# Row statistics taken where rows are made, paired normalisations in one pass, transposes in banks of two blocks

**Profiler page.** How to read it: one execution, slowest core, us unless ns; L and a number is a source line. 1 busy time by engine, 2 the same in 40 slices (tenths; PEclk the granted TensorE clock), 3 DMA queues, 4 the chain that set the end, 5 groups by cost and what they waited for, 6 DMA issues and landing times. The chain is left out here.

```text
span 3263.7 us, 40482 instructions
## 1 busy us (share of the span) xinstructions
PE 2664.3 (82%) x11832; PEld 1420.6 (44%) x11833; DVE 2261.8 (69%) x2992; ACT 1833.9 (56%) x2286; POOL 1518.6 (47%) x979
## 2 busy tenths in 40 slices
PE   7669988899888889979838964995699996449997
PEld 4323333333333333322224444994322221449996
DVE  2599999999999999967557634113777763576665
ACT  0389999999999999946614531222266661012221
POOL 2188888798888988830000100552001111026664
PEclk9789999999999999979968985996789996669997
DMA  2120000000000000021104203672412200239985
GB/s 88 54 66 0 0 0 0 0 10 0 0 0 0 10 0 0 0 48 52 32 13 107 69 14 118 154 159 62 131 37 47 47 3 5 79 90 199 200 201 135
DMA packets 110014, 181.85 MB, mean 56 GB/s; under 512 B 29403, under 2 KB 84505, under 8 KB 108177
## 3 DMA queue, kind: packets, MB, share of 16 engines
q1 hardware_dynamic: 80100, 149.77, 17.4%
q0 software_dynamic: 24320, 27.78, 4.8%
q10 hardware_dynamic: 5484, 2.96, 0.4%
HBM read 143.07 MB, written 38.73 MB: 56 GB/s over the span
## 5 line engine op out<-in xcount | busy, mean ns | idle before, releaser
L782 PE MATMUL mk_total<-mk_buf,ident 128*128 128x512 f32 x2304 | 1052.6, 604 | 159.2 <-ACT mk_buf L628 90.7
L782 PEld LDWEIGHTS mk_total<-mk_buf,ident 128*128 128x128 f32 x2304 | 423.9, 191 | 779.7 <-issue 434.8
L676 DVE SCALAR_TENSOR_TENSOR mk_lowest<-mk_buf,tab,mk_lowest 128x1024 f32<-128x1024 f32 x480 | 616.6, 1284 | 55.6 <-ACT mk_buf L617 32.8
L731 POOL TENSOR_TENSOR mk_buf<-mk_buf,mk_neg_max 128x2048 f32<-128x2048 f32 x144 | 652.1, 4560 | 0.0
L617 ACT ACTIVATE mk_buf<-keys,tab 128x1024 f32<-128x1024 f32 x480 | 565.5, 1226 | 1.9 <-PEq L495 1.9
L1156 DVE TENSOR_REDUCE a_top<-a_slot 128x2 f32<-128x1024 f32 (+3 forms) x384 | 419.3, 1120 | 145.4 <-PE a_slot L1016 102.2
L1098 ACT ACTIVATE a_pt<-a_score 128x512 f32<-128x512 f32 (+3 forms) x768 | 374.8, 563 | 180.2 <-PE a_score L1037 68.6
L687 DVE SCALAR_TENSOR_TENSOR mk_buf<-mk_buf,tab,mk_snap 128x1024 f32<-128x1024 f32 x288 | 366.9, 1275 | 4.6 <-DVE mk_snap L684 3.7
L1738 PE MATMUL m_e_hid<-m_e_xrT,m_e_w 96*128 96x128 f32 (+1 forms) x2880 | 349.1, 278 | 0.0
L1738 PEld LDWEIGHTS m_e_hid<-m_e_xrT,m_e_w 96*128 96x128 f32 (+1 forms) x2880 | 337.9, 193 | 7.1 <-issue 3.7
L624 ACT ACTIVATE mk_buf<-mk_buf 128x2048 f32<-128x2048 f32 x144 | 274.4, 1906 | 94.3 <-DVE mk_buf L687 94.3
(11 more groups left out here) (303 smaller groups left out, 3015.2 us busy)
## 6 DMA issues: line engine op xcount, KB each, us to landing
m_e_w<-in_moe_w SPq DMA_DIRECT2D x120, 576.0 KB
a_ks<-k_pieces SPq DMA_DIRECT2D x144, 64.0 KB, 2.8
a_qs<-q_pieces SPq DMA_DIRECT2D x132, 64.0 KB, 2.7
q_pieces<-p_piece SPq DMA_DIRECT2D x72, 96.0 KB, 1.9
a_ks<-k_pieces SPq DMA_DIRECT2D x36, 192.0 KB
a_qs<-q_pieces SPq DMA_DIRECT2D x33, 192.0 KB
m_sums<-mk_zeros SPq DMA_DIRECT2D x16, 384.0 KB, 4.7
k_pieces<-p_piece SPq DMA_DIRECT2D x64, 96.0 KB, 1.9
```

Source lines behind the costliest of these rows:

```text
L676: nc.vector.scalar_tensor_tensor(out=out, in0=buf[:, par, j, :], scalar=column(2, ch, g * G + j), in1=lowest[:] if j else snap[:], op0=ALU ...
L731: nc.gpsimd.tensor_tensor(part, part, neg_max[:, par, :].unsqueeze(1).to_broadcast([P, PART, W]), ALU.subtract).then_inc(off_pool, 1)
L782: mm = nc.tensor.matmul(total[par][:, w:w + 512], k["ident"][:], buf[:, par, j, w:w + 512], start=j == 0, stop=False)
```

**Timings so far.**

| | before |
|---|---|
| runs, us | 3266.42, 3266.57, 3270.79 (median 3266.57) |
| profiled execution, us | 3265.5 |
| its span in the trace, us | 3263.7 |
| mean granted TensorE clock (share of full) | 0.899 |
| busy TensorE / VectorE / ScalarE / GpSimd | 82% / 69% / 56% / 47% |

**Computes.**

```python
def _layernorm(x, axis=-1, eps=1e-05):
    m = jnp.mean(x, axis=axis, keepdims=True)
    v = jnp.var(x, axis=axis, keepdims=True)
    return (x - m) / jnp.sqrt(v + eps)
...
def _layer_norm(x, w, b):          # LN_EPS = 1e-05
    mu = jnp.mean(x, axis=-1, keepdims=True)
    var = jnp.var(x, axis=-1, keepdims=True)
    return (x - mu) * jax.lax.rsqrt(var + LN_EPS) * w + b
...
def rmsnorm(x, scale):             # EPS = 1e-05
    inv = jax.lax.rsqrt(jnp.mean(xf * xf, axis=-1, keepdims=True) + EPS)
    return (xf * inv).astype(x.dtype) * scale
...
h = _L0_tok_ref(x, ...)
h = h + _L0_attn_ref(_layernorm(h, axis=-1), ...)
# inside: x + attention(_layer_norm(x, ln1)), then x + moe(_layer_norm(x, ln2))
h = h + _L0_ffn_ref(_layernorm(h, axis=-1), ...)
h = h + _L1_attn_ref(_layernorm(h, axis=-1), ...)
# inside: x + experts(rmsnorm(x, norm_scale))
h = h + _L1_ffn_ref(_layernorm(h, axis=-1), ...)
```

**Modification.**

- `embed`, `project_out` and `combine` take the row statistics (`bn_stats`) of what they write, one tile or quarter behind the add, into a buffer that lives through the kernel; `normalise` only aggregates them.
- Where two normalisations follow each other, one call does both: the second one's scale is worked out from the first one's variance and scale. The shift of such a pair is added by GpSimd.
- Gain and shift are applied tile by tile in instructions that also subtract the mean or multiply by the scale.
- The transposes of two tiles go into one PSUM bank, four banks are used instead of two, and ScalarE copies two tiles at a time.

```diff
--- before.py
+++ after.py
@@ -218,6 +218,9 @@
                         t = b * TPB + i
                         dve.wait_ge(projected, t + 1)
                         nc.vector.tensor_tensor(h[:, t, :], outp[:, t % 2, 0:C], b2[:], ALU.add).then_inc(stored, 1)
+                        if t:
+                            dve.wait_ge(stored, t)
+                            nc.vector.bn_stats(k["stats"][:, t - 1, :], h[:, t - 1, :])
                 for b in range(B):
                     for i in range(TPB):
                         t = b * TPB + i
@@ -229,28 +232,33 @@
                     if b >= 1:
                         store(b - 1)
                 store(B - 1)
-
-
-def normalise(nc, k, sem, tag, src, dst, dstT=None, gain=None, shift=None, rms=False, ahead=()):
+                dve.wait_ge(stored, NT)
+                nc.vector.bn_stats(k["stats"][:, NT - 1, :], h[:, NT - 1, :])
+def normalise(nc, k, sem, tag, src, dst, dstT=None, gain=None, shift=None, inner=None, ahead=()):
     QT = NT // 4
+    stats = k["stats"]
     with ExitStack() as cx:
         def sb(name, shape, dt=F32):
             return cx.enter_context(nc.sbuf_tensor(tag + name, shape, dt))
-        stats = sb("stats", [P, NT, 6])
         mv = sb("mv", [P, NT, 2])
-        spread = sb("spread", [P, NT])
-        root = sb("root", [P, NT])
-        rstd = sb("rstd", [P, NT])
+        spread = sb("spread", [P, 2, NT])
+        root = sb("root", [P, 2, NT])
+        rstd = sb("rstd", [P, 2, NT])
+        square = sb("square", [P, NT])
         gain_bc = sb("gain_bc", [P, C])
         shift_bc = sb("shift_bc", [P, C])
-        slot = [cx.enter_context(nc.psum_tensor(f"{tag}slot{i}", [P, 512], F32)) for i in range(2)]
+        slot = [cx.enter_context(nc.psum_tensor(f"{tag}slot{i}", [P, 512], F32)) for i in range(4)]
         affine_in = sem(tag + "affine_in")
         chain = sem(tag + "chain")
         spread_ready, root_ready = sem(tag + "spread_ready"), sem(tag + "root_ready")
-        quarter_ready = sem(tag + "quarter_ready")
+        scaled, quarter_ready = sem(tag + "scaled"), sem(tag + "quarter_ready")
         transposed, moved = sem(tag + "transposed"), sem(tag + "moved")
         with nc.Block() as block:
             if gain is not None:
@@ -265,58 +273,81 @@
             @block.vector
             def _(dve):
                 n = [0]
-                for t in range(NT):
-                    last = nc.vector.bn_stats(stats[:, t, :], src[:, t, :])
-                link(dve, chain, n, last)
+                def do(ins):
+                    link(dve, chain, n, ins)
                 for t in range(NT):
                     last = nc.vector.bn_aggr(mv[:, t, :], stats[:, t, :])
-                link(dve, chain, n, last)
-                if rms:
-                    link(dve, chain, n, nc.vector.tensor_tensor(root[:], mv[:, :, 0], mv[:, :, 0], ALU.mult))
-                    link(dve, chain, n, nc.vector.tensor_tensor(spread[:], root[:], mv[:, :, 1], ALU.add))
-                    nc.vector.tensor_scalar(spread[:], spread[:], EPS, None, ALU.add).then_inc(spread_ready, 1)
-                else:
-                    nc.vector.tensor_scalar(spread[:], mv[:, :, 1], EPS, None, ALU.add).then_inc(spread_ready, 1)
+                do(last)
+                nc.vector.tensor_scalar(spread[:, 0], mv[:, :, 1], EPS, None, ALU.add).then_inc(spread_ready, 1)
                 dve.wait_ge(root_ready, 1)
-                link(dve, chain, n, nc.vector.reciprocal(rstd[:], root[:]))
+                do(nc.vector.reciprocal(rstd[:, 0], root[:, 0]))
+                if inner is not None:
+                    do(nc.vector.tensor_tensor(square[:], rstd[:, 0], rstd[:, 0], ALU.mult))
+                    do(nc.vector.tensor_tensor(square[:], square[:], mv[:, :, 1], ALU.mult))
+                    nc.vector.tensor_scalar(spread[:, 1], square[:], EPS, None, ALU.add).then_inc(spread_ready, 1)
                 if gain is not None:
                     dve.wait_ge(affine_in, 32 if shift is not None else 16)
-                for q in range(0, NT, QT):
-                    for t in range(q, q + QT):
-                        if rms:
-                            last = nc.vector.tensor_scalar(dst[:, t, :], src[:, t, :], rstd[:, t:t + 1], None, ALU.mult)
+                for q in range(4):
+                    tiles = range(q * QT, (q + 1) * QT)
+                    out = inner if inner is not None else dst
+                    for t in tiles:
+                        if inner is None and gain is not None:
+                            last = nc.vector.scalar_tensor_tensor(out=out[:, t, :], in0=src[:, t, :], scalar=mv[:, t, 0:1],
+                                                                  in1=gain_bc[:], op0=ALU.subtract, op1=ALU.mult)
                         else:
-                            last = nc.vector.tensor_scalar(dst[:, t, :], src[:, t, :], mv[:, t, 0:1], rstd[:, t:t + 1],
+                            last = nc.vector.tensor_scalar(out[:, t, :], src[:, t, :], mv[:, t, 0:1], rstd[:, 0, t:t + 1],
                                                            ALU.subtract, ALU.mult)
-                    part = dst[:, q:q + QT, :]
-                    if gain is not None:
-                        link(dve, chain, n, last)
-                        last = nc.vector.tensor_tensor(part, part, gain_bc[:].unsqueeze(1).to_broadcast([P, QT, C]), ALU.mult)
-                    if shift is not None:
-                        link(dve, chain, n, last)
-                        last = nc.vector.tensor_tensor(part, part, shift_bc[:].unsqueeze(1).to_broadcast([P, QT, C]), ALU.add)
-                    last.then_inc(quarter_ready, 1)
+                    if gain is None:
+                        last.then_inc(quarter_ready, 1)
+                        continue
+                    do(last)
+                    if inner is None:
+                        for t in tiles:
+                            last = nc.vector.scalar_tensor_tensor(out=dst[:, t, :], in0=dst[:, t, :], scalar=rstd[:, 0, t:t + 1],
+                                                                  in1=shift_bc[:], op0=ALU.mult, op1=ALU.add)
+                        last.then_inc(quarter_ready, 1)
+                        continue
+                    if q == 0:
+                        dve.wait_ge(root_ready, 2)
+                        do(nc.vector.reciprocal(rstd[:, 1], root[:, 1]))
+                    for t in tiles:
+                        last = nc.vector.scalar_tensor_tensor(out=dst[:, t, :], in0=inner[:, t, :], scalar=rstd[:, 1, t:t + 1],
+                                                              in1=gain_bc[:], op0=ALU.mult, op1=ALU.mult)
+                    last.then_inc(quarter_ready if shift is None else scaled, 1)
+            if inner is not None and shift is not None:
+                @block.gpsimd
+                def _(pool):
+                    pool.wait_ge(affine_in, 32)
+                    for q in range(4):
+                        pool.wait_ge(scaled, q + 1)
+                        part = dst[:, q * QT:(q + 1) * QT, :]
+                        nc.gpsimd.tensor_tensor(part, part, shift_bc[:].unsqueeze(1).to_broadcast([P, QT, C]), ALU.add)\
+                            .then_inc(quarter_ready, 1)
             @block.tensor
             def _(pe):
-                for t in range(NT if dstT is not None else 0):
-                    pe.wait_ge(quarter_ready, t // QT + 1)
-                    if t >= 2:
-                        pe.wait_ge(moved, t - 1)
-                    for c in range(2):
-                        mm = nc.tensor.transpose(slot[t % 2][0:HC, c * P:(c + 1) * P], dst[:, t, c * HC:(c + 1) * HC],
-                                                 k["ident"][:])
+                for n in range(NT // 2 if dstT is not None else 0):
+                    pe.wait_ge(quarter_ready, 2 * n // QT + 1)
+                    if n >= 4:
+                        pe.wait_ge(moved, n - 3)
+                    for i in range(2):
+                        for c in range(2):
+                            at = (2 * c + i) * P
+                            mm = nc.tensor.transpose(slot[n % 4][0:HC, at:at + P], dst[:, 2 * n + i, c * HC:(c + 1) * HC],
+                                                     k["ident"][:])
                     mm.then_inc(transposed, 1)
             @block.scalar
             def _(act):
-                act.wait_ge(spread_ready, 1)
-                nc.scalar.activation(root[:], spread[:], ACT.Sqrt).then_inc(root_ready, 1)
-                for t in range(NT if dstT is not None else 0):
-                    act.wait_ge(transposed, t + 1)
-                    nc.scalar.activation(dstT[0:HC, :, t * P:(t + 1) * P],
-                                         slot[t % 2][0:HC, 0:2 * P].rearrange("p (c t) -> p c t", c=2), ACT.Copy)\
-                        .then_inc(moved, 1)
+                for i in range(1 if inner is None else 2):
+                    act.wait_ge(spread_ready, i + 1)
```

(29 more changed lines are left out.)

**After the run.** Faster: a run takes 1.1% less time than it did.

The changed kernel takes 3227.98 us (median of 4 runs, 3223.7 to 3236.03), the kernel before 3268.68 us in the same comparison (3266.42 to 3271.96). The ratio is 0.989 with a 95% interval of 0.9861 to 0.9919: some 36 us faster, between 26 and 45 (the two medians lie 40.7 us apart). The profiled execution of the changed kernel took 3236.03 us, the longest of the four; its span is 3234.0 us, 29.7 less than before.

What follows compares the result with a forecast made beforehand. VectorE was taken to bound the five normalisation stretches, between meetings of all engines. Gains of 46.4 us less 12.2 given back left net 34 us: 3232.5 us, range 3224 to 3242.

Steps and rivals of the forecast that it cites:

- VectorE bounds the paired calls; what a stretch loses, the kernel loses: Two normalisations in a row: VectorE busy 28.82 of 33.20 and 24.38 of 30.00 us; time saved there shortens the kernel equally.
- The second pair was to take 16.5 us: Second place where two normalisations follow each other: about 16.5 us in place of 30.0, a gain of 13.5.
- First pair: 18.4 us: First two normalisations in a row: 12.5 us VectorE, 4.4 lead and tail, 1.5 GpSimd's last shift; 18.4 for 33.2.
- Lone call: 16.5 us: Single normalisation with gain and shift: about 16.5 us for 22.0, a microsecond of the gain lost waiting for gain and shift.
- Plain calls: 6.3 us off each: Two normalisations without gain or shift (17.70 us): each loses 4.3 us of statistics and 2 us of transposes.
- The term of 2 us for the transposes: Normalisations without gain or shift: four banks in place of two let TensorE run on, saving 2 us each.
- Given back: 12.2 us: Statistics taken where rows are made: 4.3 us per combine, two tiles of 0.7 us per projection, about 1.5 in the embedding.
- The strongest way to end slower: Inserted passes delay adds in all 64 tiles (22 us), lower clocks cost 22 more: about 3273 us; slower given 0.02.

**Why the prediction was right, and where its terms were off.**

The forecast was 3232.5 us, 34 less than before; measured were 3228.0, with a ratio of 0.989 (0.9861 to 0.9919), or 26 to 45 us less. The direction and the place held, and the size within its range. The main cause of the gain is the VectorE work that left the five stretches of normalisation, each of which lies between two meetings of all engines. From VectorE's first instruction there to the next stage's first load, these stretches together shrank from 120.6 to 78.7 us, by 42.0; VectorE was busy in them for 92.7 us before and 55.1 after. The embedding, the output projections and the combines, which now take the statistics of the rows that they write, took some 11 us back: the change's own account by the traces is about 31 us.

No single part carries it. With the two pairs of normalisations taken apart alone, the kernel took 3234.2 us and the two stretches grew by 8.3; with the statistics put back into the normalise calls alone, it took 3236.9 us and the traces give a net of about 7; with two banks and one-tile copies put back alone, it took 3234.2 us and the two plain calls (no gain, no shift) grew by 5.6. That is 21 of 31 us by the traces. The other 10 were not separated: they hold the gain and shift folded into per-tile passes, and what the parts share (a second statistics pass that merging removes can't be moved any more). Of the folding the traces show one price: in the lone call, which has a gain and a shift, VectorE started a quarter of the rows every 3.15 us before and every 2.76 after, 1.6 us less in four.

Point by point:

- *VectorE bounds the paired calls; what a stretch loses, the kernel loses.* In the traces it held. The second pair was to take 16.5 us and took 16.9; the stretches between the touched ones were 2.9 us longer, not shorter, of which 1.5 us is the change's.
- *First pair: 18.4 us.* This step missed: 23.4 us. It took GpSimd's addition of the shift as hidden but for its last 1.5 us, and priced the scaling pass like one that runs alone. Each addition took 1.80 to 1.88 us, and in three of four quarters one scaling pass waited for nearly all of it: four passes took 2.73 us in place of 1.25, 4.4 us in all. Without that VectorE's 17.2 us of busy time would have been 12.7, against the 12.5 foreseen. With nothing changed but the shift, put on VectorE, the passes took 1.24 us and the call 20.9. The Trainium skill, "SBUF — State Buffer", section "Who interferes with whom", says that a `tensor_scalar` in its two-port mode and a GpSimd instruction exclude each other for a whole instruction, the later one blocking fully. The trace agrees on the wait: the longest pass took 1862 ns beside an addition of 1.80 to 1.88 us, the median one 372; the mode that the pass ran in is in no row.
- *Lone call: 16.5 us.* It took 18.0. A per-tile pass with two tensors, here one that also multiplies by the gain or adds the shift, costs 1.41 us for four tiles, not the 1.18 of the plain one (eight quarter passes, 1.8 us), and VectorE waited 2.1 us, not 1, for the shift to arrive, since the scale is now ready 1.9 us after the stage begins. These two come to 2.9 us, more than was missed; where the rest was won back was not separated.
- *Plain calls: 6.3 us off each.* They gave 7.7 and 7.4. The term of 2 us for the transposes was too small: with the statistics taken out the transposes are the longer part (VectorE's last pass ends 3.3 and 3.7 us before the next stage begins), and the four banks with the two-tile copies account for 2.6 and 2.9 us of the gain. With the statistics put back the calls grew by 4.4 and 4.3 us.
- *Given back: 12.2 us.* By the traces it is 11.0: 4.1 in each combine (4.3 foreseen), about 0.5 in each projection (0.7), 1.2 in the embedding (1.5). The last combine's 4.1 us buy nothing, as foreseen: nobody reads those statistics.
- *The strongest way to end slower*, delayed adds in all 64 tiles and lower clocks, didn't happen: in the projections an add came every 0.98 us before and after, and the mean granted clock was 0.899 before and 0.905 after.

The misses partly cancel (5.0 and 1.6 us too much hope for the first pair and the lone call, 2.4 too little for the plain calls, 1.2 too much for what is given back). That the sum of 34 lies within about 3 us of the traces' 31 is in part luck. Whether the 5 us between 31 and the 36 of the measured ratio are real can't be told here: they lie inside the interval. The stretches between the touched ones add up to 3023.7, 3023.7, 3031.1 and 3031.1 us in the traces of four kernels that are alike there (the changed one and those with the pairs taken apart, with two banks, and with the shift on VectorE), and the stretch with the causal attention read 251.6 us at a granted clock of 0.85 in one and 245.6 at 0.88 in another.

**What to carry to other kernels.**

Before a pass is moved, look for a stage whose engine idles in each step: beside matmuls that set the pace (0.62 us idle before each add) 16 statistics instructions cost half a microsecond here, and in the combines, where VectorE is the last to end, they cost their full 4.1. Before work is handed to GpSimd, look at what VectorE runs beside it: in the first pair an addition of 1.8 us held VectorE for about 1.5 us in three of four quarters, and the stage took 2.5 us longer than with the addition on VectorE. When a pass in front of them goes, look at what had been hidden behind it, here the loads of gain and shift and the transposes.

**What the runs showed of the hardware.**

- A scaling pass over 128x192 floats (0.37 us, 0.30 in a row of them) took 1.86 us beside a GpSimd addition of 128x768 floats; the additions took 1.80 to 1.88 us.
- Transposing two tiles of 128x192 floats took 0.85 us with four banks and one copy for both tiles, and 1.19 with two banks and a copy for each, in the same stretch of the kernel; ScalarE's idle time in the rows of both kernels ended on TensorE.
- Runs of one kernel differ more than many of these effects: 3249 to 3270 us for the kernel before (11 runs), 3224 to 3236 for the changed one (4).
